# A decoder layer: order of VectorE's and ScalarE's work in gate and up's first chunk

### What does this kernel compute?

```python
def _dequant(qweight, scales, qzeros, g_idx):
    w = (qw[:, None, :] >> shifts[None, :, None] & MAXQ).reshape(-1, qweight.shape[1])
    z = ((qz[:, :, None] >> shifts[None, None, :] & MAXQ) + 1).reshape(qzeros.shape[0], -1)
    s = scales[g_idx]
    return (w.astype(scales.dtype) - z[g_idx].astype(scales.dtype)) * s
...
h = jax.nn.silu(xf @ Wg) * (xf @ Wu)      # 1792 x 2752
out = h @ Wd
x = _layernorm(x + out)
```

### What does the change do?

In chunk 0 only (`known(i, 1)`), VectorE scales the second weight and makes tile 1's rows of h before `sum_lo` of pair 0, and makes tile 2's rows of h and scales the down weight before `sum_lo` of pair 1. ScalarE makes its parts of tiles 1 and 2 ahead of `sum_hi` of pairs 0 and 1. The order in the other chunks, on the other engines and in the DMA queue is the same.

```diff
@@ -1029,19 +1029,29 @@
                 if more:
                     dequant(q, 0, 1 - s, e + s)
                     masked(q + 1, 1, 1 - s, e + s)
+                if known(i, 1):
+
+                    scaled(q + 1, 1)
+                    hidden(i, 1)
                 for p in pair(i, 0):
                     sum_lo(p)
-                hidden(i, 1)
+                if not known(i, 1):
+                    hidden(i, 1)
+                    if more:
+                        scaled(q + 1, 1, s_cmb if mixed(i + 1) else None)
                 if more:
-                    scaled(q + 1, 1, s_cmb if mixed(i + 1) else None)
                     masked(down_no(i), 2, s, i)
+                if known(i, 1):
+                    hidden(i, 2)
+                    scaled(down_no(i), 2)
                 for p in pair(i, 1):
                     sum_lo(p)
                 if more and mixed(i + 1):
                     dve.wait_ge(s_tl, TL0 + 2 * NPAIR)
                     weight_sums(q + 1, i + 1)
-                hidden(i, 2)
-                if not is_last(i):
+                if not known(i, 1):
+                    hidden(i, 2)
+                if not known(i, 1) and not is_last(i):
                     scaled(down_no(i), 2)
                 for p in pair(i, 2):
                     sum_lo(p)
```

### What does the profiler show before the change?

How to read it: one execution, slowest core, us unless ns; L and a number is a source line. 1 busy time by engine, 2 the same in 40 slices (tenths; PEclk the granted TensorE clock), 3 DMA queues, 4 the chain that set the end, 5 groups by cost and what they waited for, 6 DMA issues and landing times.

```text
span 1847.0 us, 26676 instructions
## 1 busy us (share of the span) xinstructions
PE 1737.1 (94%) x9784; PEld 979.2 (53%) x9784; DVE 1069.9 (58%) x1656; ACT 494.4 (27%) x734; POOL 502.6 (27%) x326
## 2 busy tenths in 40 slices
PE   5898899897899988998999999999999899999998
PEld 3666644486777754444444444444445344444443
DVE  7788550656788875667777777787775211111111
ACT  3222210354555543233323323233232100000000
POOL 0221378223333425543323223223231000000000
PEclk9999999999999999999999999999999999999999
DMA  9342571599999977763231321322313822122120
GB/s 324 102 130 80 158 205 34 120 209 231 225 236 239 232 166 156 179 143 80 56 88 48 81 62 48 95 48 62 81 45 79 324 101 107 53 106 106 53 106 23
DMA packets 335590, 231.89 MB, mean 126 GB/s; under 512 B 288224, under 2 KB 302624, under 8 KB 333348
## 3 DMA queue, kind: packets, MB, share of 16 engines
q1 hardware_dynamic: 329284, 227.85, 47.8%
q10 hardware_dynamic: 6240, 3.15, 0.6%
HBM read 122.93 MB, written 60.83 MB: 99 GB/s over the span
## 4 chain that ended last, share of the span: by engine, by line
PE 45%; issue 28%; DVE 11%; SPq 6%; DMA 5%; POOL 3%; ACT 1%; DVEq 0%; POOLq 0%; ACTq 0%
PE psum L1647 44%; SPq L2178 4%; DMA arena<-arena 3%; DMA arena<-in_x 2%; DVE arena L810 1%; POOL small L1162 1%; POOL arena L1171 1%; PE psum L1899 1%; PE psum L1825 1%; DVE arena L1016 1%; DVE arena L1014 1%; DVE arena L1011 1%; DVE arena L875 1%; DMA x_parts_scratch<-arena 1%; SPq L2085 1%
## 5 line engine op out<-in xcount | busy, mean ns | idle before, releaser
L1647 PE MATMUL psum<-arena 128*128 128x448 f16 (+6 forms) x7176 | 1273.0, 338 | 50.7 <-DMA arena<-arena 24.6
L1647 PEld LDWEIGHTS psum<-arena 128*128 128x128 f16 (+3 forms) x7176 | 752.3, 109 | 552.8 <-issue 89.4
L2002 PE MATMUL psum<-arena 128*128 128x512 f16 x1820 | 393.5, 379 | 6.4 <-DMA arena<-down_weights_scratch 3.7
L2002 PEld LDWEIGHTS psum<-arena 128*128 128x128 f16 x1820 | 177.7, 98 | 222.2 <-DMA arena<-down_weights_scratch 5.4
L1245 POOL TENSOR_TENSOR arena<-arena 128x1024 f16<-128x1024 f32 (+1 forms) x60 | 149.8, 2509 | 417.0 <-ACT arena L1456 417.0
L1144 DVE SCALAR_TENSOR_TENSOR arena<-psum,small,arena 128x512 f32<-128x512 f32 x28 | 20.9, 751 | 331.9 <-PE psum L2002 331.9
L1162 POOL TENSOR_TENSOR small<-small 112x1 f32<-112x1 f32 (+1 forms) x46 | 50.9, 1107 | 510.7 <-DVE small L471 510.7
L1547 ACT ACTIVATE arena<-arena,small 128x448 f32<-128x448 f32 x68 | 45.5, 668 | 208.6 <-DVE arena L1076 145.2
L1456 ACT ACTIVATE arena<-arena 128x1024 f16<-128x1024 f32 (+1 forms) x60 | 68.8, 1173 | 120.2 <-DVE arena L852 91.9
L1236 POOL TENSOR_TENSOR arena<-arena 128x224 f16<-128x224 f32 x64 | 55.6, 869 | 124.9 <-ACT arena L1427 124.8
L850 DVE TENSOR_TENSOR arena<-arena,psum 128x1024 f32<-128x1024 uint32 x65 | 79.1, 1217 | 2.9 <-PE psum L1825 0.9
(11 more groups left out here) (213 smaller groups left out, 1207.3 us busy)
## 6 DMA issues: line engine op xcount, KB each, us to landing
h_scratch<-arena SPq DMA_DIRECT2D x84, 224.0 KB, 2.9
arena<-h_scratch SPq DMA_DIRECT2D x13, 1376.0 KB, 6.0
arena<-in_ctx SPq DMA_DIRECT2D x32, 512.0 KB, 5.2
arena<-in_x SPq DMA_DIRECT2D x32, 448.0 KB, 5.6
x_scratch<-arena SPq DMA_DIRECT2D x32, 448.0 KB, 3.6
arena<-x_scratch SPq DMA_DIRECT2D x32, 448.0 KB, 4.7
arena<-in_L_ffn_down_qweight SPq DMA_DIRECT2D x21, 512.0 KB
down_weights_scratch<-arena SPq DMA_DIRECT2D x20, 512.0 KB, 3.8
```

The source lines that it names most:

```text
L1647: mm = pe.matmul(out, a, r, start=(k == 0), stop=(k == len(pairs) - 1))
L2002: mm = pe.matmul(bk[2 * s + c], ht[s][:, i, a, :], weights_of(i, w, c), start=(i == 0 and (w, a) == PASSES[0]), stop=(i == NI - 1 and (w, ...
```

### How fast was the old version?

| what | value |
|---|---|
| time, median of 3 (lowest to highest) | 1846.81 us (1845.61 to 1848.7) |
| the profiled execution's own time, and its span | 1848.76 us, 1847.0 us |
| TensorE matmul busy | 1737.1 us, 94% |
| VectorE, ScalarE, GpSimd busy | 1069.9, 494.4, 502.6 us |
| granted clock, 715 to 718 us, 719 to 722 us, 726 us on | 1.00, 0.50, 1.00 |
| the down gather's selection (L2262): issued, issue to landing | 711.8 us, 4.3 us |
| DMA share, 730 to 740 and 760 to 770 us | 0.92, 0.97 |

### What was predicted before the run?

TensorE, busy 94% of the span, was taken as the bound. Up to 7.2 us saved, less a new 0.3 to 1 us wait, gave 6.4 us, less some tenths: 1840.7 us, range 1838.8 to 1844.0.

### Did it help?

About level: a run takes 0.43% less time than it did.

| | before | after |
|---|---|---|
| time, median of 6 (lowest to highest) | 1846.88 us (1844.94 to 1850.56) | 1839.6 us (1835.03 to 1842.51) |
| ratio, 95% interval | | 0.9957 (0.994 to 0.9973) |
| span of the profiled execution | 1847.0 us | 1833.3 us |
| TensorE matmul busy | 1737.1 us | 1737.8 us |

The kernel became faster by 7.3 us, 0.43%. The two profiled executions differ by 13.7 us, which is more, so the two traces are lined up first. It stands at 705.01 us before and at 698.13 us after. Those 6.88 us lie in code that is the same in both kernels. Only what follows the mark is read.

The account below looks back on a forecast made before the run.

Parts of the forecast that it names:

- The wait at the down gather: Chunk 0, after tile 2: TensorE's 5.79 us wait for the second weight's scaling would go, the gather running near 716.1.
- The half clock behind it: Behind that wait: the lower clock would go, 96 matmuls taking 18.33 us instead of 19.37, and the gather about 0.6, not 1.04.
- GpSimd's low part of the second weight: Before up's first product of chunk 1: ready at 730.7 again or half a microsecond later; TensorE waits 0.3 to 1 us.
- VectorE's moved work might slow GpSimd: Chunk 0: low part about half a microsecond later; kernel slower, 1849 us, if pair 1's sums slipped about 9 us (chance 0.04).
- The sum: End of up's first tile in chunk 1 moves from 742.16 to about 735.8, 6.4 us gained, less some tenths by the end.

### Why was the prediction right, and what it left out?

The main cause of the gain of 7.3 us (1846.88 to 1839.6 us, ratio 0.9957): in chunk 0 TensorE no longer stands for 5.79 us ahead of the gather for the down weights, and no longer runs at half clock behind that wait, because VectorE scales the second weight (up's weight for chunk 1) 11.2 us sooner (the scaling ends 5.50 us after the weight's masking began, before 16.66), and because the rows of h of tiles 1 and 2, which free the PSUM banks that TensorE writes next, come ahead of VectorE's and ScalarE's parts of the row sums that only later chunks use, so that no new wait opens behind the old one. From the start of that masking to the end of up's first product of chunk 1 ("the stretch" below) it took 37.09 us before and 30.35 us after.

Point by point:

- The wait at the down gather, 5.79 us, would go whole. It did: the gather runs right behind tile 2's products, at 709.21 us, with no wait. The prediction said that the scaling came late "only because two row sum parts stood ahead of it". Tile 1's rows of h stood ahead of it too: with these and tile 2's moved and the scaling left late, the wait shrank from 5.79 to 4.31 us.
- The half clock behind it would go as well, 1.04 us on 96 matmuls and the gather's own slowness. It did: the granted clock of the whole stretch rose from 0.91 to 1.00, and gather and matmuls took 0.60 and 13.79 + 4.71 us in place of 1.04 and 19.37.
- GpSimd's low part of the second weight would end where it did, or half a microsecond later, and TensorE would wait 0.3 to 1 us for it. It ended 25.64 us after the masking's start, before 25.71, and the wait was 0.29 us. In part that was luck: the loads for pair 1 let that pair's sums begin 0.40 us later than before, and the first sum then took 0.48 us less (1.28 in place of 1.76). In the trace of the kernel with the down weight's scaling put back, the sums began 0.62 us earlier, the low part ended at 25.03 us, and there was no wait at all.
- VectorE's moved work might slow GpSimd. It did not: GpSimd ended pair 0's sums and the low part behind them 10.84 us after the masking's start, before 11.33. The two moved scaling operations took 1.22 us each beside a busy GpSimd, as they do elsewhere. What was slowed is VectorE's first row sum part, now behind them: it took 4.24 us in place of 1.44. It began at 705.82 us, while GpSimd worked without a pause until 708.97, and ended 1.09 us behind that. That cost TensorE nothing, as pair 0's parts ended 13.1 us after the masking's start (before 12.4), ahead of the loads that pair 1's sums wait for. The masking took 2.92 us, against 1.22 us for most of the others of its kind, as it had before. In the trace of before it began at 705.01, while an operation of GpSimd ran from 704.73 to 706.86, and ended 1.07 us behind that one's end; GpSimd's next operation, a sum begun at 706.81, took 2.27 us in place of 1.28. The Trainium skill ("SBUF — State Buffer", section "SBUF: two separate sides") says that an operation of VectorE with two SBUF inputs and one of GpSimd that reads SBUF lock each other out, while VectorE's dedicated ports wait on nobody. By that rule the masking and the row sum part (two inputs in SBUF) can be held up and the scaling (one input in PSUM) cannot; the traces agree, 2.92, 4.24 and 1.22 us.
- The sum, 6.4 us up to the end of up's first product of chunk 1, with some tenths lost later. Measured by the traces: 6.74 us there, and 6.82 us from the masking to the end. Nothing was lost later: the three stretches behind differ by +0.02, -0.30 and +0.20 us between the two traces. The reason given, that the next chunks' chains start from TensorE's products, fits, but no run tested it. The sum was 0.3 us too small: the low part came at its old time and the wait at the lower edge of its range.
- What the prediction left out: it put the whole wait down to the late scaling, and let tile 3 and gate's next tile simply run on behind the gather, without asking whether their banks were free. They were, because the rows of h had moved too; the prediction's number was right there without that reason. With the scaling moved alone, TensorE passed the gather at once and then stood 1.60 us for tile 1's rows of h and 4.24 us for tile 2's, 5.84 us in all, and the stretch took 37.50 us, no gain. With the rows of h moved (and the down weight's scaling with them) and the second weight's scaling left late, the gather still waited 4.31 us and the stretch took 36.64 us. Alone the two moves are worth -0.4 and +0.45 us, together 6.7. In the trace of before, this second limit was hidden. Tile 2's rows of h ended there at 732.40 us:

```profile
731.73 0.67 DVE L864 SCALAR_TENSOR_TENSOR arena<-psum,small,arena 128x448 f32<-128x448 f32 x1
```

TensorE, late from the first wait, came to need their banks at about 733.0 (an estimate: 722.79 us, the usual 9.2 us of tile 3's 48 matmuls, and the 1.04 us that the half clock cost there).

- The pieces: with tile 1's rows of h left behind the first pair's row sum parts on VectorE and ScalarE, the stretch took 31.40 us, so those rows are worth 1.05 us. With the down weight's scaling left behind the second pair's row sum parts it took 29.74 us, followed by two waits of 0.81 and 0.72 us, and from the masking to the end 1135.94 us against 1135.17; that move is worth some 0.8 us by the end.

The 7.3 us of the medians and the 6.82 us of the two traces agree within the runs' scatter. The profiled executions differ by 13.7 us, of which 6.88 us lie ahead of anything changed. What makes that earlier part vary is open; in six traces that masking began between 698.13 and 708.46 us, though all the code ahead of it is the same.

### What carries over to other kernels?

When one wait is to be taken away, look for the operation that stands just behind it in time on the other engine: a second operand or buffer that was ready "just in time" becomes the next wait, and the moves may pay only together, as the two did here. Follow the engine's next three or four needs (here the gather, the banks of two tiles, the low part) and give each its time of readiness in the new order. Line two traces up at the last event that the change cannot have touched before reading any difference of spans.

### What did the runs show of the hardware?

The clock's cost was not in step with the length of the wait. After 5.79 us of standing the gather and the next 96 matmuls took 20.41 us (1.04 + 19.37). After only 4.31 us, in the kernel with the rows of h early and the second weight's scaling late, they took 21.47 us (1.04 + 20.43), against 18.94 us (0.61 + 18.33) undisturbed. After 4.24 us, in the kernel with the scaling moved alone, the granted clock was still full through the wait and fell only once TensorE was at work again:

```profile
732.00:734.00 2.00, 0.00 (x0) 0.00 (x0) 1.98 (x2) 0.51 (x1) 0.97 (x1) 1.00 0.85 281
734.00:735.00 1.00, 0.29 (x2) 0.20 (x3) 0.65 (x2) 0.26 (x1) 0.00 (x0) 1.00 0.95 254
735.00:736.00 1.00, 1.00 (x7) 0.47 (x6) 0.58 (x2) 0.32 (x1) 0.00 (x0) 0.88 1.55 186
736.00:737.00 1.00, 1.00 (x4) 0.39 (x3) 1.00 (x2) 0.00 (x0) 0.00 (x0) 0.50 0.93 208
```

Its 48 matmuls took 10.94 us in place of the usual 9.25. A wait of 1.59 us, in the kernel with tile 1's rows of h left behind the row sum parts, cost no clock (96 matmuls in 18.32 us). So each of the three longer waits cost 1.5 to 2.5 us beyond itself, and the longest of them cost the least. The Trainium skill ("TensorE: Matmul & The Clock Gate", section "Part 1: The HAM clock gate") says that the monitor's window runs free of the program, so that the point of transition depends on where in it the work lands; these three dips agree with that, none of them proves it.
